# A graph layer ahead of two expert levels: the routing steps of the graph stage in another order, and x on GpSimd's queue

## The chip, the cores and the metric

The kernel runs on one core of a Trainium2 chip. TensorE multiplies matrices; VectorE (DVE in the profile), ScalarE (ACT) and GpSimd (POOL) work elementwise; SyncE (SP) issues most transfers. Each engine takes its own instructions strictly in program order, and engines wait for one another on semaphores. The metric is the device time of one execution in microseconds (us). Times in the text count from the first instruction of the profiled execution.

## The reference

x is 2048 x 256, adj 2048 x 2048, the first level has 4 experts, the second 8, each 256 to 1024 to 256, and each token goes to its two best.

```
def gnn(x, adj, W, b):
    dis = (adj.sum(axis=1) + 1e-8) ** -0.5
    return (dis[:, None] * adj * dis[None, :] @ x) @ W.T + b

def moe_level(x, Wr, W1, b1, W2, b2, k=2):
    probs = softmax(x @ Wr)
    dispatch = one_hot(top_k(probs, k)).sum(axis=-2)
    xm = x[:, :, None, :] * dispatch[..., None]
    h = relu(einsum('bsed,edf->bsef', xm, W1) + b1)
    y = einsum('bsef,efd->bsed', h, W2) + b2
    return sum(y * probs[..., None], axis=2)

x = x + gnn(layernorm(x), adj, ...)
x = x + moe_level(moe_level(layernorm(x), level 0), level 1)
```

## The kernel before

The 2048 tokens are 16 blocks of 128. In a **first stage** each block of adj is scaled, transposed on TensorE and kept in the large buffer `R` as two float16 parts (high and low), and `v`, the layernormed x times the graph weights, is made in two parts as well.

The **graph stage**, which the change is about, runs over four groups of four blocks. For a block, `product` on TensorE does 48 matmuls (16 pieces of adj, high by high, high by low, low by high) into one of two PSUM buffers `Y`. GpSimd has meanwhile added the bias to that block of x (`xb`, L880; one of two buffers, x coming from DRAM into `xin`). DVE then makes x1 (`yout`, L1156: product times scale plus `xb`), its mean and variance (L1159 to L1163), GpSimd the power -0.5 of the variance (`rstd`, L886), and DVE the normed block `xr` (L1170). x1 goes to DRAM by SP.

The rest is routing. TensorE transposes `xr` (`route_t_pe`, L449), ScalarE copies the transpose out of PSUM (L457), and TensorE multiplies it by the router weights: the logits (`route_logits_pe`, L464). With the logits of all four blocks, DVE and ScalarE make the softmax and the two best experts (`route_picks_dve`, L500 to L532; `disp` marks the picks, L529). From the marks TensorE makes each token's place in its expert's list (`route_pos_pe`, the position sums, L477 to L480), and DVE the row numbers (`route_slots_dve`, `slot`, L539 to L551). ScalarE and DVE pack each block's rows in two float16 parts (`pack_act` L569, `pack_dve` L576), and GpSimd scatters them to the DRAM buffer `arena`, two indirect transfers a block (`scatter_pool`, L587). A second thread of the stage prepares the weights of one expert a group: SP loads W1 and W2 (1 MB each, `w_load`), ScalarE squares them (`w_square`, L322), TensorE sums the squares over partitions (`w_sum`, L332), DVE makes the scale (`w_scale`, L345 to L352), ScalarE the high part (`w_high`, L366), DVE the low part (`w_low`, L373).

The order on each engine is written out by hand in the functions `group_gnn` (`group` on TensorE and ScalarE), called by `in_groups` for each group with `new` (it has products) and `old` (there is a group before it whose routing is to be ended), and once more with `new` false for what is left. Two groups are written out, the other two are turns of a loop.

Once all rows are scattered, the **tile stage** of level 0 fetches rows of an expert 256 at a time (the ids and a transposing load, L664 and L665) and runs the two layers (L1404, L1418). A **middle stage** gathers the results and routes again, then come the tiles of level 1 and the output.

## Time and profile before

| | us |
|---|---|
| median of three runs | 865.05 (860.99 to 867.36) |
| time of the profiled execution | 861.48 |
| its span, first to last instruction | 859.7 |
| busy in the span: TensorE, DVE, ScalarE, GpSimd | 691.2, 511.7, 439.7, 268.5 |

The time of an execution and the span of its trace differ by 1.8 us, which lie outside the first and last instruction. Busy times are sums over stages with different limits, so what a stage waits for is read in its own timeline. The page's mean granted clock of TensorE over the whole span is 0.884 of full speed.

### The profile page before, as it was taken

How to read it: one execution, taken by the hardware profiler on the slowest of the kernel's cores; microseconds unless marked ns; L12 is line 12 of the kernel's file. 1: busy time of each engine (PE TensorE's matmuls, PEld its weight loads, DVE VectorE, ACT ScalarE, POOL GpSimd, SP SyncE). 2: the span in 40 equal slices, each digit the busy share in tenths (PEclk: the TensorE clock that was granted, in tenths of full speed). 3: DMA queues.
4: the chain of work that ended last, by engine and by line, in shares of the span. 5: the costliest groups of instructions: out<-in, count | busy, mean ns of one | idle time of the engine just before them, and what ended most of it. 6: DMA issues, size and time to landing. Idle time of an engine off the chain costs nothing. (4 is left out here: it accounts for less than half of the span.)

```text
span 859.7 us, 21087 instructions
## 1 busy us (share of the span) xinstructions
PE 691.2 (80%) x5784; PEld 594.9 (69%) x5785; DVE 511.7 (60%) x1263; ACT 439.7 (51%) x740; POOL 268.5 (31%) x429
## 2 busy tenths in 40 slices
PE   5667599869508999999999586149999999999951
PEld 3556388758506888888888455148888888888840
DVE  4899846565473677776555378627774444444418
ACT  5888625324334788886444032148875444444510
POOL 4555311345450232223222125701332223222210
PEclk9998899879657999999999755579999999999985
DMA  8766154444233354442210512464522212112426
GB/s 273 231 220 211 34 154 138 122 148 133 105 111 89 104 146 148 144 146 55 57 50 26 182 63 74 156 178 130 146 64 51 49 49 55 49 49 49 136 86 234
DMA packets 107391, 99.88 MB, mean 116 GB/s; under 512 B 67009, under 2 KB 93058, under 8 KB 105090
## 3 DMA queue, kind: packets, MB, share of 16 engines
q1 hardware_dynamic: 97618, 75.45, 30.4%
q0 software_dynamic: 7296, 19.97, 6.5%
q10 hardware_dynamic: 2416, 3.70, 1.5%
q8 instruction: 32, 0.52, 0.3%
q14 instruction: 29, 0.24, 0.1%
HBM read 60.25 MB, written 30.47 MB: 106 GB/s over the span
## 5 line engine op out<-in xcount | busy, mean ns | idle before, releaser
L1029 ACT ACTIVATE U<-Z,tprm 128x256 f32<-128x256 f32 x352 | 178.4, 557 | 197.0 <-PE Z L1406 151.6
L1404 PE MATMUL Z<-xT,R 128*128 128x256 f16 x704 | 193.8, 275 | 41.1 <-DMA xT<-arena 39.7
L1215 DVE TENSOR_TENSOR rows<-U 128x512 f16<-128x512 f32 x176 | 122.0, 693 | 122.1 <-ACT U L1035 118.8
L1418 PE MATMUL Y<-R,U 128*128 x704 | 191.9, 273 | 2.3 <-DVE yout L1190 2.3
L1405 PE MATMUL Z<-xT,R 128*128 128x256 f16 x704 | 193.7, 275 | 0.0
L1406 PE MATMUL Z<-xT,R 128*128 128x256 f16 x704 | 193.7, 275 | 0.0
L1419 PE MATMUL Y<-R,U 128*128 x704 | 191.9, 273 | 0.0
L1420 PE MATMUL Y<-R,rows 128*128 x704 | 191.9, 273 | 0.0
L919 POOL DMA_INDIRECT ys<-yout,yid x88 | 86.1, 978 | 330.8 <-DVE yout L1190 301.0
L1404 PEld LDWEIGHTS Z<-xT,R 128*128 x704 | 70.2, 100 | 53.8 <-issue 44.7
L1348 PE MATMUL Y<-U,R 128*128 128x256 f16 x256 | 73.4, 287 | 3.8 <-DVE U L1134 3.8
L1418 PEld LDWEIGHTS Y<-R,U 128*128 128x128 f16 x704 | 68.9, 98 | 10.9 <-issue 2.9
L1406 PEld LDWEIGHTS Z<-xT,R 128*128 x704 | 69.5, 99 | 8.9
L1405 PEld LDWEIGHTS Z<-xT,R 128*128 x704 | 69.5, 99 | 8.0
L1419 PEld LDWEIGHTS Y<-R,U 128*128 128x128 f16 x704 | 68.9, 98 | 8.0
L1420 PEld LDWEIGHTS Y<-R,rows 128*128 128x128 f16 x704 | 68.9, 98 | 7.9
L1349 PE MATMUL Y<-U,R 128*128 128x256 f16 x256 | 73.5, 287 | 0.0
L1350 PE MATMUL Y<-U,R 128*128 128x256 f16 x256 | 73.1, 286 | 0.0
L1213 DVE CAST U<-U 128x512 f16<-128x512 f32 x88 | 37.7, 428 | 43.2 <-ACT U L1029 43.0
L373 DVE SCALAR_TENSOR_TENSOR R<-stage,wscl,R 128x2048 f32 (+1 forms) x24 | 56.1, 2349 | 10.1 <-ACT R L366 9.9
L587 POOL DMA_INDIRECT arena<-rows,slot x40 | 45.4, 1136 | 51.2 <-DVE rows L578 38.7
L457 ACT ACTIVATE xT<-PX 128x256 f32<-128x256 f32 x32 | 12.2, 381 | 93.5 <-PE PX L449 93.5
(225 smaller groups left out, 1088.4 us busy)
## 6 DMA issues: line engine op xcount, KB each, us to landing
stage<-in_L_ffn_W_dram SPq DMA_DIRECT2D x24, 1024.0 KB, 5.9
stage<-in_adj_dram SPq DMA_DIRECT2D x8, 1024.0 KB, 5.9
U<-in_adj_dram SPq DMA_DIRECT2D x8, 1024.0 KB, 5.6
R<-ys SPq DMA_DIRECT2D x16, 512.0 KB, 6.8
yout<-in_x_dram SPq DMA_DIRECT2D x32, 128.0 KB, 2.3
pad_rows<-zeros SPq DMA_DIRECT2D x8, 256.0 KB, 5.1
x_dram<-yout SPq DMA_DIRECT2D x16, 128.0 KB, 2.2
R<-x_dram SPq DMA_DIRECT2D x1, 2048.0 KB, 10.1
```

What stands on the lines that cost most here:

```text
L919: pool.indirect_dma_start(ys[l], bass.IndirectOffsetOnAxis(ap=yid[:, h, i:i + 1], axis=0), yout[:, h, i, :], None).then_inc(y_sent[h], 16)
L1029: act.activation(hid[:, c, :], Z[:, c, :], ACT.Relu, bias=tprm[:, h, 2 + c:3 + c], scale=tprm[:, h, 0:1]).then_inc(hid_made, 1)
L1215: dve.tensor_tensor(hid_lo[:, h, 2 * q:2 * q + 2, :], hid[:, 2 * q:2 * q + 2, :], hid_hi[:, h, 2 * q:2 * q + 2, :], ALU.subtract).then_inc ...
L1348: pe.matmul(Y[:, b % 2, :], hi, v[:, j, 0, :], start=(j == 0), stop=False)
L1349: pe.matmul(Y[:, b % 2, :], hi, v[:, j, 1, :], start=False, stop=False)
L1350: ins = pe.matmul(Y[:, b % 2, :], lo, v[:, j, 0, :], start=False, stop=(j == NB - 1))
L1404: pe.matmul(Z[:, c, :], hi, xT[:, h, k, :], start=(k == 0), stop=False)
L1405: pe.matmul(Z[:, c, :], hi, xT[:, h, KD + k, :], start=False, stop=False)
L1406: ins = pe.matmul(Z[:, c, :], lo, xT[:, h, k, :], start=False, stop=(k == KD - 1))
L1418: pe.matmul(Y[:, i, :], hid_hi[:, h, c, block], hi, start=(c == 0), stop=False)
L1419: pe.matmul(Y[:, i, :], hid_hi[:, h, c, block], lo, start=False, stop=False)
L1420: ins = pe.matmul(Y[:, i, :], hid_lo[:, h, c, block], hi, start=False, stop=(c == FC - 1))
```

## The change

It rewrites the order of the graph stage; the arithmetic stays as it is.

- On TensorE `product` calls `routing()` after half of its matmuls. The logits of the block before the last stand there, and in the fourth product of a group the position sums of the group before. The transposes stay behind the product.
- Logits and position sums of odd groups go to PSUM banks of their own (`p_logs`, `p_poss`), so a group waits for the group before the last.
- DVE makes the picks ahead of the third block and the slots ahead of the fourth; a block's pack goes between its variance and `xr`; scale and low parts of the weights are spread over the first two blocks.
- ScalarE's high parts and squares, and SP's two weight loads, are spread one a block.
- x, but for its first two blocks, is fetched by GpSimd behind the add that frees the buffer.
- Rows of groups after the first have buffers of their own in parts of `R` that the products have done with, and the scatters of a group are moved to the blocks of the next but one.
- All four groups are written out, without a loop.

```diff
-        p_log = Zq[:, 0, 0:GB * EM].rearrange("p (b e) -> p b e", b=GB)
-        p_pos = Zq[:, 1, 0:GB * EM].rearrange("p (b e) -> p b e", b=GB)
+        p_logs = [Zq[:, 2 * i, 0:GB * EM].rearrange("p (b e) -> p b e", b=GB) for i in range(2)]
+        p_poss = [Zq[:, 2 * i + 1, 0:GB * EM].rearrange("p (b e) -> p b e", b=GB) for i in range(2)]
...
-            if some(g):
-                pe.wait_ge(logits_shifted, g)
+            if g + l > 1:
...
-            if some(2 * g):
-                pe.wait_ge(slots_made, 2 * g)
+            if g + l > 1:
+                pe.wait_ge(slots_made, 2 * (g - 1 + l))
...
+                here = p_poss[g % 2][:, b, 0:E]
...
-            for b in range(GB):
-                if l == 0 and some(2 * 16 * g):
-                    dve.wait_ge(rows_sent[b], 2 * 16 * g)
...
+            G = q // GB - NG * l
+            if l == 0 and G > 0:
+                return R[:, (NG + 1 - G) * WSLOT:(NG + 2 - G) * WSLOT][:, b * 2 * RW:(b + 1) * 2 * RW].rearrange("p (r w) -> p r w", r=2)
+            return rows[:, b] if G == 0 else rows_1[:, G - 1, b]
...
-            elif some((q - b) * 8):
-                act.wait_ge(rows_sent[b], (q - b) * 8)
+            elif q >= GB:
+                act.wait_ge(graph_summed, q - b + GB)
...
-                    sp.wait_ge(xn_made, NB)
-                    if some(q - 1):
-                        sp.wait_ge(bias_added, q - 1)
-                    sp.nop(nofuse=True)
-                    sp.dma_start(xin[:, b % 2, :], x[at((NB - GB - GB * g + b) * P, P), :]).then_inc(x_loaded[b % 2], 16)
+                    if q < 2:
+                        sp.wait_ge(xn_made, NB)
+                        sp.dma_start(xin[:, b, :], x[at((NB - GB + b) * P, P), :]).then_inc(x_loaded[b], 16)
                     if b:
                         store_x1(g * GB + b - 1, g, b - 1)
-                    if b == 1:
-                        w_load(sp, *turn_gnn(g))
-                    if isinstance(g, int):
-                        store_pad_rows(EM // 2 * g + b)
+                    if b == 1 or b == 2:
+                        w_load(sp, *turn_gnn(g), ms=(b - 1,))
+                    if b >= 2:
+                        store_pad_rows(2 * g + b - 2)
...
+                        if q < 2:
+                            pool.wait_ge(x_loaded[b], ring(NB + q, b))
+                        else:
+                            pool.wait_ge(x_fetched[b % 2], q // 2 * 16)
...
-                    if old and b == GB - 1:
-                        for b2 in range(2):
-                            scatter_pool(pool, 0, g - 1, q - b - GB + b2, b2)
+                        if q + 2 < NB:
+                            after = (q + 2) // GB, (q + 2) % GB
+                            pool.wait_ge(bias_added, q + 1)
+                            pool.dma_start(xin[:, b % 2, :], x[at((NB - GB - GB * after[0] + after[1]) * P, P), :]).then_inc(x_fetched[b % 2], 16)
...
-                    if b == 0 and (not isinstance(g, int) or g >= 2):
-
-                        for b2 in range(2, GB):
-                            scatter_pool(pool, 0, g - 2, g * GB - 2 * GB + b2, b2)
+                    if old and b == GB - 1:
+                        scatter_pool(pool, 0, g - 1, q - b - GB, 0)
+                    if g >= 2 and b < GB - 1:
+                        scatter_pool(pool, 0, g - 2, (g - 2) * GB + b + 1, b + 1)
                 if not new:
-                    for b2 in range(2, GB):
+                    for b2 in range(1, GB):
                         scatter_pool(pool, 0, g - 1, g * GB - GB + b2, b2)
...
-            in_groups(pool, group_gnn, 2)
+            in_groups(pool, group_gnn, NG)
...
+            def group_gnn(g, new, old):
+                for b in range(GB):
+                    q = g * GB + b
+                    if old and b == (2 if new else 1):
+                        route_exp_act(act, 0, g - 1)
+                    if not new and b == 0:
+                        route_copy_act(act, q - 1, GB - 1)
+                    if old:
+                        pack_act(act, 0, q - GB, b)
+                    if new and q >= 1:
+                        route_copy_act(act, q - 1, (b - 1) % GB)
+                    if old and new and b < 2:
+                        w_high(act, *turn_gnn(g - 1), ms=(b,))
+                    if new and b >= 2:
+                        w_square(act, *turn_gnn(g), ms=(b - 2,))
+
+            in_groups(act, group_gnn, NG)
...
-                    if old and not new and b == GB - 1:
-                        w_scale(dve, "gnn", *turn_gnn(g - 1))
-                    if old and not new and b == 0:
+                    if old and new and b == 2:
                         route_picks_dve(dve, 0, g - 1, NB - GB * g)
-                    if old:
-                        pack_dve(dve, 0, q - GB, b, (NB - GB + GB + b) - GB * g)
-                    if old and new and b == 0:
-                        w_scale(dve, "gnn", *turn_gnn(g - 1))
+                    if old and new and b == 3:
+                        route_slots_dve(dve, 0, g - 1)
...
+                    if not new and b == 1:
+                        route_picks_dve(dve, 0, g - 1, NB - GB * g)
+                    if old:
+                        pack_dve(dve, 0, q - GB, b, (NB - GB + GB + b) - GB * g)
+                    if new:
...
-                    if old and new and b == 1:
-                        route_picks_dve(dve, 0, g - 1, NB - GB * g)
-                    if old and b == (2 if new else 0):
+                    if old and b == (0 if new else 3):
+                        w_scale(dve, "gnn", *turn_gnn(g - 1))
+                    if old and new and b < 2:
+                        w_low(dve, *turn_gnn(g - 1), ms=(b,))
+                    if not new and b == 1:
                         route_slots_dve(dve, 0, g - 1)
-                    if old and new and b == 0:
-                        w_low(dve, *turn_gnn(g - 1))
...
+            in_groups(dve, group_gnn, NG)
...
-            def product(g, b):
...
+                    if j == NB // 2:
+                        routing()
...
+            def group_gnn(g, new, old):
+                for b in range(GB):
+                    q = g * GB + b
+
+                    def routing():
+                        if old or b >= 2:
+                            route_logits_pe(pe, 0, g if b >= 2 else g - 1, q - 2, (b - 2) % GB)
+                        if old and b == 3:
+                            route_pos_pe(pe, 0, g - 1)
+
+                    if new:
+                        product(g, b, routing)
+                    if old and new and b == 0:
+                        w_sum(pe, "gnn", *turn_gnn(g - 1))
+                    if (new or b == 0) and (old or b):
+                        route_t_pe(pe, q - 1, (b - 1) % GB)
+                    if not new and b < 2:
+                        route_logits_pe(pe, 0, g - 1, q - 2, (b - 2) % GB)
+                    if not new and b == 1:
+                        route_pos_pe(pe, 0, g - 1)
+                    if not new and b == 3:
+                        w_sum(pe, "gnn", *turn_gnn(g - 1))
...
+            in_groups(pe, group_gnn, NG)
```

TensorE in the second group, from the third product on, before: transposes (L449), logits (L464) and position sums (L477, L480) all stand behind the whole product, and the fourth product behind the position sums.

```order
L1349 MATMUL Y<-U,R 128x256
L1350 MATMUL Y<-U,R 128x256
L449 MATMUL PX<-ident,xr 128x128 x2
L464 MATMUL Z<-wr,xT 128x4 x2
L477 MATMUL Z<-tot,ones 128x4
L480 MATMUL Z<-disp,before 128x4
```

The same engine after, in the middle of the fourth product (L1366 to L1368); L465 are logits, L479 and L482 position sums:

```order
L1366 MATMUL Y<-U,R 128x256
L1367 MATMUL Y<-U,R 128x256
L1368 MATMUL Y<-U,R 128x256
L465 MATMUL Z<-wr,xT 128x4 x2
L479 MATMUL Z<-tot,ones 128x4
L482 MATMUL Z<-disp,before 128x4
```

The position sums have moved by half a product, behind 24 matmuls of the fourth; 24 more follow them.

DVE in the second group before, from `xr` of the first block (L1170) to the picks of the group before (from L500); both low parts (L373) come ahead of the second block's x1 (L1156):

```order
L1170 TENSOR_SCALAR xr<-yout,mv,rstd 128x256
L373 SCALAR_TENSOR_TENSOR R<-stage,wscl,R 128x2048
L373 SCALAR_TENSOR_TENSOR R<-stage,wscl,R 128x8x256
L576 SCALAR_TENSOR_TENSOR rows<-xr,lv,rows 128x2x256
L578 COPY rows<-ids 128x2
L1156 SCALAR_TENSOR_TENSOR yout<-Y,gscale,xT 128x256
L1159 BN_STATS stat<-yout 128x6
L1161 BN_AGGR mv<-stat 128x2
L1163 TENSOR_SCALAR vare<-mv 128x1
L1170 TENSOR_SCALAR xr<-yout,mv,rstd 128x256
L500 TENSOR_REDUCE rs<-Z 128x4
```

After, from the scale's last step (L353) to the picks (from L503); the low parts are L374, the pack L579 and L581, `xr` L1186:

```order
L353 TENSOR_SCALAR wscl<-winv 128x2
L374 SCALAR_TENSOR_TENSOR R<-stage,wscl,R 128x2048
L1167 SCALAR_TENSOR_TENSOR yout<-Y,gscale,xT 128x256
L1170 BN_STATS stat<-yout 128x6
L1172 BN_AGGR mv<-stat 128x2
L1174 TENSOR_SCALAR vare<-mv 128x1
L579 SCALAR_TENSOR_TENSOR rows<-xr,lv,rows 128x2x256
L581 COPY rows<-ids 128x2
L1186 TENSOR_SCALAR xr<-yout,mv,rstd 128x256
L374 SCALAR_TENSOR_TENSOR R<-stage,wscl,R 128x8x256
L503 TENSOR_REDUCE rs<-Z 128x4
```

One low part has gone behind the second block, the pack between variance and `xr`, and a group's first low part now follows the scale at once.

GpSimd at the third group's first block before: the add (L880), the power (L886) and four scatters (L587) ahead of the next add; the other rows are the loop's.

```order
L880 TENSOR_TENSOR xT<-yout,bB 128x256
L885 REGISTER_ALU
L886 TENSOR_TENSOR rstd<-vare,half 128x1
L582 ISA
L583 REGISTER_ALU
L587 DMA arena<-rows,slot 9728x514 x2
L583 REGISTER_ALU
L587 DMA arena<-rows,slot 9728x514 x2
L880 TENSOR_TENSOR xT<-yout,bB 128x256
```

After (add L884, x load L888, power L891, scatters L590):

```order
L884 TENSOR_TENSOR xT<-yout,bB 128x256
L888 DMA yout<-in_x_dram 128x256
L891 TENSOR_TENSOR rstd<-vare,half 128x1
L590 DMA arena<-rows,slot 9728x514 x2
L884 TENSOR_TENSOR xT<-yout,bB 128x256
L888 DMA yout<-in_x_dram 128x256
L891 TENSOR_TENSOR rstd<-vare,half 128x1
L590 DMA arena<-rows,slot 9728x514 x2
```

Each of the group's blocks now has two scatters behind its power, and an x load between add and power. Behind the last power there are 16 scatters.

## Rows read from the trace of the kernel before

**Rows 1.** Busy table: stretch, busy us (and count) by engine, clock, DMA share, GB/s:
```profile
106.30:229.10 122.80, 104.16 (x903) 90.44 (x904) 72.07 (x219) 41.87 (x61) 40.29 (x48) 0.87 0.43 133
```

**Rows 2.** Timeline of TensorE, graph stage: start, us, operation, [idle <-releaser].
```profile
136.14 0.50 PE L332 MATMUL PT<-wstat,ones 128*128 128x1 f32 x4
...
137.12 0.27 PE L1348 MATMUL Y<-U,R 128*128 128x256 f16 x1
...
142.36 0.38 PE L449 MATMUL PX<-ident,xr 128*128 128x128 f32 x2
...
142.94 0.27 PE L1348 MATMUL Y<-U,R 128*128 128x256 f16 x1
...
166.57 0.50 PE L332 MATMUL PT<-wstat,ones 128*128 128x1 f32 x4
...
183.84 0.66 PE L449 MATMUL PX<-ident,xr 128*128 128x128 f32 x2 [4.66 <-issue]
...
187.78 0.19 PE L477 MATMUL Z<-tot,ones 128*128 128x4 f16 x1 [2.64 <-DVE disp L529]
...
201.02 0.50 PE L332 MATMUL PT<-wstat,ones 128*128 128x1 f32 x4
```

**Rows 3.** Timeline of TensorE, first stage.
```profile
47.88 0.44 PE L1307 MATMUL PX<-ident,yout 128*128 128x128 f32 x2 [2.05 <-DVE yout L1093]
```

**Rows 4.** Busy table of the stretch around it.
```profile
45.00:54.00 9.00, 6.09 (x35) 5.15 (x34) 8.24 (x17) 6.91 (x12) 6.05 (x6) 0.81 0.63 231
```

**Rows 5.** Timeline of DVE, graph stage.
```profile
136.68 0.16 DVE L345 TENSOR_SCALAR wnorm<-PT 128x2 f32<-128x2 f32 x1 [0.30 <-PE PT L332]
...
137.89 0.17 DVE L352 TENSOR_SCALAR wscl<-winv 128x2 f32<-128x2 f32 x1
...
148.61 0.17 DVE L500 TENSOR_REDUCE rs<-Z 128x4 f32<-128x16 f32 x1
...
152.79 0.18 DVE L529 TENSOR_TENSOR disp<-rt 128x16 f16<-128x16 f32 x1
...
161.05 0.48 DVE L1156 SCALAR_TENSOR_TENSOR yout<-Y,gscale,xT 128x256 f32<-128x256 f32 x1 [0.49 <-PE Y L1350]
...
162.32 0.15 DVE L1163 TENSOR_SCALAR vare<-mv 128x1 f32<-128x1 f32 x1
...
166.45 0.81 DVE L1170 TENSOR_SCALAR xr<-yout,mv,rstd 128x256 f32<-128x256 f32 x1 [3.97 <-POOL rstd L886]
...
172.02 0.41 DVE L1170 TENSOR_SCALAR xr<-yout,mv,rstd 128x256 f32<-128x256 f32 x1 [0.66 <-POOL rstd L886]
```

**Rows 6.** Groups by line and shape, 106.3 to 261.8: busy us, mean ns | idle.
```profile
L587 POOL DMA_INDIRECT arena<-rows,slot x32 | 37.5, 1173 | 20.9 <-DVE rows L578 10.5 <-issue 8.0 <-DVE rows L576 2.1
...
L373 DVE SCALAR_TENSOR_TENSOR R<-stage,wscl,R 128x2048 f32 x4 | 9.2, 2350 | 0.1
...
L366 ACT ACTIVATE R<-stage,wscl 128x2048 f32 x4 | 7.8, 1994 | 2.6 <-DVE wscl L352 2.6
```

**Rows 7.** Timeline of GpSimd, graph stage and its tail.
```profile
173.71 1.97 POOL L587 DMA_INDIRECT arena<-rows,slot  x1 [0.31 <-issue]
...
179.24 0.73 POOL L880 TENSOR_TENSOR xT<-yout,bB 128x256 f32<-128x256 f32 x1
...
232.26 0.57 POOL L886 TENSOR_TENSOR rstd<-vare,half 128x1 f32<-128x1 f32 x1
...
251.84 0.96 POOL L587 DMA_INDIRECT arena<-rows,slot  x1 [0.30 <-issue]
...
253.11 2.54 POOL L587 DMA_INDIRECT arena<-rows,slot  x1 [0.30 <-DVE prm L438]
```

**Rows 8.** Timeline of SP's queue and TensorE, start of the tiles.
```profile
257.74 0.43 SPq L664 DMA_DIRECT2D xid<-arena  x1
...
261.85 0.39 PE L1404 MATMUL Z<-xT,R 128*128 128x256 f16 x1 [19.13 <-DMA xT<-arena]
```

**Rows 9.** DMA issues on the page: count, KB each, us to landing.
```profile
stage<-in_L_ffn_W_dram SPq DMA_DIRECT2D x24, 1024.0 KB, 5.9
```

More of the change, by code:

```diff
@@ L150, in bass_gnn_moe @@
         cpick = sb("cpick", [P, EM])
-        slot = [sb("slot0", [P, 1, GB, 2], I32), sb("slot1", [P, NG, GB, 2], I32)]
+        slot = [sb(f"slot{l}", [P, NG, GB, 2], I32) for l in range(2)]
         cnt = sb("cnt", [1, 8, EM])
@@ L268, in bass_gnn_moe @@
         x_loaded = [sem(f"x_loaded{h}") for h in range(2)]
+        x_fetched = [sem(f"x_fetched{h}") for h in range(2)]
         adj_loaded = [sem(f"adj_loaded{h}") for h in range(4)]
@@ new lines, in group_gnn @@
+            def group_gnn(g, new, old):
+                for b in range(GB):
+                    q = g * GB + b
[6 more added lines that the diff above has]
+                        product(g, b, routing)
+                    if old and new and b == 0:
+                        w_sum(pe, "gnn", *turn_gnn(g - 1))
[7 more added lines that the diff above has]
+                        w_sum(pe, "gnn", *turn_gnn(g - 1))
@@ new lines, in group_mid @@
+            def group_mid(g, new, old):
+                G = g + NG
+                if new:
+                    if g == 0:
+                        pe.wait_ge(cb_loaded, 2 * GB * 16)
+                    pe.wait_ge(coef_kept, 1)
+                for b in range(GB):
+                    q = G * GB + b
+                    if new:
+                        pe.wait_ge(xr_made, q - 1)
+                        pe.matmul(Y[:, b % 2, :], cT_all[CW * b:CW * (b + 1), g * P:(g + 1) * P], CB[CW * b:CW * (b + 1), :], start=True, stop=True).then_inc(corr_made, 1)
+                    if b == 0 and old:
+                        route_t_pe(pe, q - 1, GB - 1)
+                        route_logits_pe(pe, 1, G - 1, q - 2, GB - 2)
+                        if not new:
+                            route_logits_pe(pe, 1, G - 1, q - 1, GB - 1)
+                    if b == 1:
+                        if new:
+                            route_t_pe(pe, q - 1, 0)
+                        if new and old:
+                            route_logits_pe(pe, 1, G - 1, q - 2, GB - 1)
+                    if b >= 2 and new:
+                        route_t_pe(pe, q - 1, b - 1)
+                        route_logits_pe(pe, 1, G, q - 2, b - 2)
+                    if b == 2 and old:
+                        route_pos_pe(pe, 1, G - 1)
@@ L1470, in _ @@
             peaks_pe(pe, 2, 2)
[L1471 removed]
+            in_groups(pe, group_mid, NG)
             count(1)
```

95 lines of the change are left out of this document (26 added, 69 removed).

## The prediction

> **What bounds the kernel now.** I read the busy table of the stretches first, then TensorE's timeline in the graph stage, then those of DVE and GpSimd. In the stretch of the graph products TensorE is busy 104 of 122.8 us at a mean granted clock of 0.87 [rows 1], and between its end and the first expert tile at 261.85 [rows 8] it has next to nothing. No engine is full: the stage is a chain of waits.
>
> At full clock a product takes 142.36 - 137.12 = 5.24 us, and the transposes and logits behind it 142.94 - 142.36 = 0.58: 5.82 a block, 23.3 a group of four [rows 2]. What a group really takes is seen by the weight sums behind its first product. They stand at 136.14, 166.57 and 201.02: 30.4 and 34.5 us [rows 2]. In the third group TensorE idles 4.66 us ahead of the transposes of its second block and 2.64 more ahead of the position sums [rows 2], which wait for the picks on DVE; the fourth product, queued behind both, needs neither. Such idling also halves the clock: in the first stage a wait of 2.05 us [rows 3] lies in a stretch whose mean clock is 0.81 over 9 us [rows 4], so 9 x 0.19 = 1.7 us of matmul time are lost.
>
> **The change part by part.** Up to 136.14 nothing on TensorE's path is moved but half a microsecond of logits, so I lay the new order out from there with the durations of the rows. I call the groups 1 to 4 and the blocks 0 to 15, in the order in which they are run.
>
> *Logits and position sums later, banks in turn.* The position sums of group 1 now stand in the middle of block 7's product instead of ahead of it. TensorE does the weight sums (to 136.50), transposes, two products with their logits (0.22 + 2 x 5.82), half of the next (2.62) and its logits, and is at the position sums at 151.3. The cover gained is half a product, some 3 us; the transposes of block 5 keep their place, and lose their wait only if DVE comes earlier.
>
> *What DVE has done by then.* Its new order is: block 4, weight scale, low part of W1, block 5, low part of W2, picks. A block takes 162.32 + 0.15 - 161.05 = 1.42 us from x1 to the variance; then comes GpSimd's power, 0.66 of waiting, which the pack now fills to about 0.75; then xr, 0.41, or 0.81 where GpSimd's add runs beside it, as in groups 1 and 2 [rows 5]. So 2.6 or 3.0. The scale takes 137.89 + 0.17 - 136.68 = 1.4, the picks up to disp 152.79 + 0.18 - 148.61 = 4.36 [rows 5], a low part 2.35, ScalarE's high part 1.99 [rows 6]. The high part ran beside block 4 before; now the low part follows the scale at once, and DVE waits the high part out, 2 us a group. From 136.25: 3.0 + 1.4 + 2.0 + 2.35 + 3.0 + 2.35 + 4.36 = 18.4, so the picks are there at 154.7. Block 5's xr comes at 148, as its product 6 ends: the first wait is gone. The second stays, 3.3 us in the middle of a product. Since 2.05 halved the clock [rows 3, 4], I charge 1.7. Position sums 0.4, half product 2.6, clock 1.7, transposes and the next product with logits 5.8: group 3's first product ends at 165.2, against 166.6.
>
> *Group 3, and x on GpSimd's queue.* The same DVE steps with the cheap xr are 17.6 us: picks at 182.9, x1 of block 10 at 183.1. Here GpSimd enters. From now on it has two scatters behind each power, and the next add of x stands behind them. A scatter is 0.96 and 0.30 of issue, 1.26; the add is 0.73, the power 0.57 [rows 7]. Block 10: variance 184.5, power 185.1, scatters 187.7, add 188.4. Only now can x1 of block 11 start, and a turn later (1.42 + 0.65 + 2.53 + 0.73 = 5.35) that of block 12, at 193.8. TensorE, with its clock loss, ends block 12's product at 193.4: the clock is covered here, and GpSimd is late instead. Before, this point was 201.02.
>
> *Group 4.* 193.8 + 17.5 = 211.3 for the picks, x1 of block 14 at 211.5, variance 212.9, power 213.6, scatters 216.1, add 216.8, x1 of block 15 at 216.9, its power ends at 219.0. Before, it ended at 232.83 [rows 7]: 13.8 us saved.
>
> *The tail.* Behind that power GpSimd has 16 scatters, for blocks 8 to 15; before it had 4, a wait for the slots, and 8. 16 x 1.265 = 20.2, so 239.2. The slots of group 4 are there some 11 us after x1 (xr 2.6, transposes, copy and logits 1.5, picks 4.4, pack and slots 2), when eight of the 16 are still to come: no wait. Before, the last scatter ended at 255.65, 1.6 us of which were stretch beside a low part: 2.54 for 0.96 [rows 7]. The way from there to the tile loads, 257.74, and to the tile at 261.85 [rows 8] is kept: 6.2. First tile at 245.4 instead of 261.85: **-16.5 us**, of which only 2.7 come from the tail.
>
> *The x loads on GpSimd.* 14 loads leave SP for GpSimd, between add and power. The trace has no such row. From below: SP's issue of a small load, 0.43 [rows 8]; from above: the longest indirect DMA, 2.54 [rows 7]. The time from add to variance, 1.42 + 0.1, covers it up to 1.5 us. I take 1.0, nearest to the undisturbed scatter: nothing. At 2.54 each block with scatters would lose 1.0, eight of them 8 us. It isn't a gain in the sum either, as no wait for x is on the path laid out.
>
> *Weight work spread, own row buffers.* A weight load takes 5.9 us to land [rows 9]; it is asked for when its low part is done and squared one to two products later, under which it lies. If it came 3 us late, ScalarE would be held in group 2 to 4 and the next pack with it, but DVE waits for a product there: nothing. The wait for sent rows that goes away isn't among the waits above: nothing. The groups written out in full drop register and branch instructions, on engines with slack: nothing, at most 1 us of gain.
>
> *A rule against this change.* One scatter took 1.97 us [rows 7] while a low part ran, twice the undisturbed 0.96. The Trainium skill, page "SBUF — State Buffer", section "Who interferes with whom", has a DVE instruction with two SBUF inputs and a GpSimd instruction that reads SBUF keep each other out for a whole instruction, and it lets DMAs issued from GpSimd starve behind DVE while those of the other queues don't. The row agrees for scatters. By that rule the x loads that meet a low part, two a group, could take up to 2.35 us more, and the sum would be the same, since the next power waits for a block that DVE does only after that low part.
>
> **Sum.** 861.48, the profiled execution's own time (859.7 of it span), less 16.5 is 845. The median of the three runs, 865.05, lies 3.6 higher; on its footing it is 848.5. The result will be a median: I say **848**.
>
> **Rivals.**
> *Everything finds its cover.* If neither the high part nor the picks kept anyone waiting, a group would cost 23.3 + 0.4 + 0.4 = 24.1 and the last product end at 136 + 2 x 24.1 + 17.8 = 202; power 2.3 later, 20.2 of scatters, 6.2: first tile at 231, -31, 834 by the median. For it: DVE's own work of a group is 4 x 2.6 + 1.4 + 4.7 + 4.5 + 1 = 22 us. Against: low part and picks stand in a fixed order behind ScalarE. Chance 0.10.
>
> *GpSimd is dearer than these rows, or the wait longer.* With scatters at 1.6 us, between the mean of 1.17 [rows 6] with its issue and the stretched 1.97, the tail's sixteen cost 5.4 more and the three waits behind scatters 0.7 each: 7.5. With loads at 2.54 it is 8. With position sums that wait 3 us longer in each of three groups, 9. Each leaves about -8: 857. Chance 0.16.
>
> *The x load chokes GpSimd: slower.* Its place is the turn add, load, power, scatters: 0.73 + 0.57 + 2.53 and some 0.1 without the load, against 5.82 a block on TensorE. Above 1.9 us a load GpSimd sets the pace, and each further microsecond is paid up to 13 times. To eat 16.5 and 8.7 more it must cost 1.9 + 25/13 = 3.8 us: 874. Against: the dearest DMA issue of GpSimd is 2.54. Chance 0.05.
>
> That the change doesn't do what it says is half in the sum: the wait for the picks is moved by half a product and stays.
>
> **Numbers.** Forecast 0.69, full cover 0.10, dear GpSimd or longer waits 0.16, slower 0.05. The forecast's own range: 2.5 us less without clock loss and dear xr, 3 to 5 more with stretched scatters, and the runs' spread: 842 to 854. The whole range goes on towards the full cover and to the dear GpSimd: **837 to 858**. A measurement of this kernel tells a change from none at about 1%, 8.7 us, so faster means below 856.4: full cover, forecast and a quarter of the dear case, 0.83; within 1%, the rest of it, 0.12; slower 0.05.
>
> **What would show it.** In the changed trace: no idle ahead of the transposes of a group's second block; one wait of 2 to 4 us a group ahead of the position sums, inside a product, ended by disp; DVE idle some 2 us ahead of the first low part, ended by ScalarE; x1 of blocks 11, 12 and 15 released by GpSimd's add; x loads of about 1 us on GpSimd; 16 scatters in a row at 1.26 after the last power; first tile near 245. I am wrong if the wait at the position sums is over 5 us, if a load costs GpSimd over 2, or if the tail's scatters wait for slots.

## The result and the profile after

The median of 20 runs is **859.46 us** (857.64 to 861.90), that of 20 runs of the kernel before 867.00 (860.99 to 869.11): a ratio of 0.9923 (95% interval 0.9910 to 0.9936), which is 5.5 to 7.8 us of 867. Forecast were 848, on a footing of 865.05, and a range from 837 to 858: 17 us less were forecast, and under half of that came (7.5). The profiled execution took 859.35 with a span of 857.5 (before: 861.48 and 859.7).

The first expert tile starts at 255.59, before at 261.85 [rows 8]: **-6.3 us** in the graph stage, where -16.5 was forecast. Executions start their first block up to 3 us apart, so from here on I count the first tile from x1 of the first block: 142.0, 142.3 and 141.8 in three profiles of the changed kernel, 148.2, 148.7 and 148.9 in three of the kernel before.

TensorE in the third group, to be held against [rows 2]: the wait of 4.66 at the transposes is down to 0.50, that at the position sums (L479) stands inside the fourth product as 2.55, and a new one of 0.66 is ahead of the logits (L465), for which ScalarE copies the transpose behind the exponential of the picks and a pack. The weight sums (L333) stand behind a group's first product: in the third group at 166.63, in the fourth at 197.47; before, 166.57 and 201.02.

```profile
166.63 0.50 PE L333 MATMUL PT<-wstat,ones 128*128 128x1 f32 x4
...
179.34 0.44 PE L450 MATMUL PX<-ident,xr 128*128 128x128 f32 x2 [0.50 <-DVE xr L1186]
...
183.06 0.61 PE L465 MATMUL Z<-wr,xT 128*128 128x4 f32 x4 [0.66 <-ACT xT L458]
...
186.22 0.18 PE L479 MATMUL Z<-tot,ones 128*128 128x4 f16 x1 [2.55 <-DVE disp L532]
...
191.64 0.38 PE L450 MATMUL PX<-ident,xr 128*128 128x128 f32 x2
...
197.47 0.50 PE L333 MATMUL PT<-wstat,ones 128*128 128x1 f32 x4
...
255.59 0.39 PE L1439 MATMUL Z<-xT,R 128*128 128x256 f16 x1 [19.92 <-DMA xT<-arena]
```

The half product behind the position sums runs from the end of the last of them, 186.75, to the transposes at 191.64: 4.9 us where 2.62 were reckoned. The stretch shown, which takes in the last position sums too, has a granted clock of 0.50.

```profile
186.50:191.60 5.10, 5.10 (x34) 3.67 (x32) 3.15 (x14) 0.00 (x0) 3.08 (x3) 0.50 0.81 239
```

DVE in the same group, with x1 of block 4 ahead and of block 15 behind, to be held against [rows 5]: x1 (L1167), variance (L1174), pack (L579), `xr` (L1186), the low parts (L374), the first and the marking step of the picks (L503, L532). The low part waits 2.14 for ScalarE; x1 of block 8 at 167.47, of block 11 at 192.51 and of block 12 at 198.51 wait for GpSimd's add.

```profile
136.28 0.48 DVE L1167 SCALAR_TENSOR_TENSOR yout<-Y,gscale,xT 128x256 f32<-128x256 f32 x1 [2.89 <-PE Y L1368]
...
167.47 0.48 DVE L1167 SCALAR_TENSOR_TENSOR yout<-Y,gscale,xT 128x256 f32<-128x256 f32 x1 [3.10 <-POOL xT L884]
...
168.75 0.15 DVE L1174 TENSOR_SCALAR vare<-mv 128x1 f32<-128x1 f32 x1
...
168.82 0.74 DVE L579 SCALAR_TENSOR_TENSOR R<-xr,lv,R 128x512 f16<-128x512 f32 x1
...
170.03 0.41 DVE L1186 TENSOR_SCALAR xr<-yout,mv,rstd 128x256 f32<-128x256 f32 x1 [0.39 <-POOL rstd L891]
...
173.99 2.35 DVE L374 SCALAR_TENSOR_TENSOR R<-stage,wscl,R 128x2048 f16<-128x2048 f32 x1 [2.14 <-ACT R L367]
...
181.47 0.16 DVE L503 TENSOR_REDUCE rs<-Z 128x4 f32<-128x16 f32 x1
...
185.99 0.17 DVE L532 TENSOR_TENSOR disp<-rt 128x16 f16<-128x16 f32 x1
...
186.50 0.48 DVE L1167 SCALAR_TENSOR_TENSOR yout<-Y,gscale,xT 128x256 f32<-128x256 f32 x1
...
192.51 0.48 DVE L1167 SCALAR_TENSOR_TENSOR yout<-Y,gscale,xT 128x256 f32<-128x256 f32 x1 [2.12 <-POOL xT L884]
...
198.51 0.48 DVE L1167 SCALAR_TENSOR_TENSOR yout<-Y,gscale,xT 128x256 f32<-128x256 f32 x1 [3.03 <-POOL xT L884]
...
223.56 0.48 DVE L1167 SCALAR_TENSOR_TENSOR yout<-Y,gscale,xT 128x256 f32<-128x256 f32 x1 [2.11 <-POOL xT L884]
```

GpSimd between blocks 11 and 12, to be held against [rows 7]: add, x load (L888), power (L891), two scatters, next add. One turn is 197.68 - 191.69 = 5.99 us. The power takes 1.00, before 0.57.

```profile
191.69 0.73 POOL L884 TENSOR_TENSOR xT<-yout,bB 128x256 f32<-128x256 f32 x1
...
192.71 0.59 POOL L888 DMA_DIRECT2D yout<-in_x_dram  x1 [0.30 <-POOL xT L884]
...
194.03 1.00 POOL L891 TENSOR_TENSOR rstd<-vare,half 128x1 f32<-128x1 f32 x1 [0.73 <-DVE vare L1174]
...
195.22 1.17 POOL L590 DMA_INDIRECT arena<-R,slot  x1 [0.19 <-issue]
...
196.69 0.97 POOL L590 DMA_INDIRECT arena<-R,slot  x1 [0.31 <-issue]
...
197.68 0.73 POOL L884 TENSOR_TENSOR xT<-yout,bB 128x256 f32<-128x256 f32 x1
```

The tail: the last power ends at 226.08, 16 scatters follow, and the last ends at 249.54, three of them stretched, to 1.42, 2.64 and 1.95.

```profile
225.07 1.01 POOL L891 TENSOR_TENSOR rstd<-vare,half 128x1 f32<-128x1 f32 x1 [1.60 <-DVE vare L1174]
...
226.26 1.16 POOL L590 DMA_INDIRECT arena<-R,slot  x1 [0.19 <-issue]
...
236.59 1.42 POOL L590 DMA_INDIRECT arena<-R,slot  x1 [0.30 <-DVE R L579]
...
244.64 2.64 POOL L590 DMA_INDIRECT arena<-R,slot  x1 [0.30 <-DVE prm L439]
...
247.59 1.95 POOL L590 DMA_INDIRECT arena<-R,slot  x1 [0.30 <-issue]
```

### The profile page after: what moved, and what is told of

The parts are those of the page before. It is cut to its first block and busy times, and to the rows that moved or that the text cites. A ratio compares the mean times of both kernels' runs of the same rounds, so it can differ in the third digit from the quotient of the medians.

```text
span 857.5 us, 20573 instructions
## 1 busy us (share of the span) xinstructions
PE 694.0 (81%) x5784; PEld 596.2 (70%) x5785; DVE 511.4 (60%) x1263; ACT 439.2 (51%) x740; POOL 282.1 (33%) x443
## 5 line engine op out<-in xcount | busy, mean ns | idle before, releaser
L1366 PE MATMUL Y<-U,R 128*128 128x256 f16 x256 | 73.8, 288 | 3.8 <-DVE U L1149 3.8
L1368 PE MATMUL Y<-U,R 128*128 128x256 f16 x256 | 73.8, 288 | 0.0
L374 DVE SCALAR_TENSOR_TENSOR R<-stage,wscl,R 128x2048 f16<-128x2048 f32 (+1 forms) x24 | 56.3, 2350 | 16.4 <-ACT R L367 16.4
L367 ACT ACTIVATE R<-stage,wscl 128x2048 f16<-128x2048 f32 (+1 forms) x24 | 47.8, 1998 | 23.4 <-DVE wscl L353 12.9
L590 POOL DMA_INDIRECT arena<-R,slot x48 | 52.0, 1084 | 21.3 <-issue 11.9
```

What stands on the lines that cost most here:

```text
L1366: pe.matmul(Y[:, b % 2, :], hi, v[:, j, 0, :], start=(j == 0), stop=False)
L1368: ins = pe.matmul(Y[:, b % 2, :], lo, v[:, j, 0, :], start=False, stop=(j == NB - 1))
```

## Experiments

All times of runs are medians; ratios are to the kernel before on the same chip. "First tile" is from x1 of the first block, and gains in it are against the 142.0 of the first profile, unless another is named; the three profiles of the changed kernel lie 0.4 apart.

**The changed kernel and the kernel before again.**

> The changed kernel itself, a second time. In its first profile the graph stage's first expert tile came 6.3 us earlier than before (255.59 for 261.85), but only 2.1 us of that were left at the end, since TensorE's clock stayed low for longer at the start of the second level's tiles (562 to 582). If that loss is a matter of chance, the time from first tile to end, 601.9 us in the first profile, comes out shorter here, nearer to the 597.9 of before, while the first tile stays within 1 us of 255.6. If the change itself causes it, both come out as in the first profile. Time 859.5, within 2.

> The kernel before, a second time. Four profiles of the changed kernel and its variants needed 601 to 602 us from the first expert tile to the end, the only one of before 597.9, and its time, 861.5, lay well under the median of 866 to 867. If the second half of the program costs both kernels the same, this profile has about 602 us there, with the first tile again near 261.9 or a little later, and the 6.3 us of the graph stage are the whole gain. If the change costs some 4 us behind the graph stage, it has 598 again.

> The kernel before once more, for a profile from the same chip as the three runs beside it. Profiles so far: 597.9 and 598.2 us from the first expert tile to the end before the change, 601.9 and 602.3 after it, but not from one chip. If the second half really costs the changed kernel 4 us more, this one has 598 and the next 602; if that was the chip, both have the same.

> The changed kernel beside the kernel before on one chip: first tile some 6.5 us earlier, counted from x1 of the first block (142.1 for 148.5). From there to the end 602 if the change itself costs 4 us there, the same as the kernel before beside it if the chip did.

Measured: after_again 860.06, ratio 0.9924 (0.9895 to 0.9954), first tile 142.3, and 602.3 us from there to the end; before_again 862.63, 148.7 and 598.2; then, on one chip, before_same 863.08, 148.9 and 597.7; after_same 856.51, ratio 0.9934 (0.9909 to 0.9960), 141.8 and 598.2. So the change does not always cost 4 us behind the graph stage: the same program has them in two profiles and not in the third. Nor do the medians show such a cost: on the chips of after_again and after_same those of the kernel before and the changed one lie 6.2 and 6.3 us apart (866.22 and 860.06, 862.85 and 856.51), about what the first tile gains. Most of the 4 lie at the start of the second level's tiles. Four microseconds about a pause of 2.11 us of TensorE, first of the first profile, then of after_same, with stretch, busy times and, before the last two columns, the clock:

```profile
574.00:578.00 4.00, 4.00 (x24) 2.89 (x23) 2.30 (x8) 2.82 (x5) 0.54 (x4) 0.59 0.01 1
```

```profile
572.00:576.00 4.00, 4.00 (x39) 3.58 (x37) 2.52 (x8) 3.72 (x6) 1.02 (x4) 1.00 0.16 34
```

In the one the mean clock behind the pause is 0.59, in the other it stayed at 1.00. What decides it was not found.

**x1 and GpSimd's adds.** The add of x and its load go one block ahead of the power:

```diff
-                    if new:
...
-                        pool.tensor_tensor(xb[:, b % 2, :], xin[:, b % 2, :], bB[:, :], ALU.add).then_inc(bias_added, 1)
...
+                    if new and q == 0:
+                        add_bias(0)
+                    if new and q + 1 < NB:
+                        add_bias(q + 1)
```

`add_bias(q)` holds the add and the load of the lines removed.

> Only GpSimd's order is changed: the add of x (and the x load behind it) stands one block ahead, before the power of the block, so no scatter stands between a power and the add that the next x1 needs. Theory 1 (the two scatters behind each power hold x1 of blocks 8, 11, 12 and 15, which miss 0.85, 2.1, 1.1 and 1.0 us by it): x1 of block 8 comes 0.85 earlier, of 12 some 1.9, of 15 some 2.9, and the first tile is near 252.7, the time 856.5. Rival (the adds only fill time in which DVE or TensorE would be late anyway): x1 of block 12 less than 0.7 earlier, the first tile less than 1 us.

Measured: 857.79, ratio 0.9907 (0.9879 to 0.9935), first tile 140.9, a gain of 1.1. The rival holds, but for 0.1 us at the first tile: x1 of block 12 comes 0.5 us earlier, where the theory had 1.9, and x1 of blocks 11 and 12 no longer waits for GpSimd, but for TensorE, about as long.

```profile
193.54 0.48 DVE L1173 SCALAR_TENSOR_TENSOR yout<-Y,gscale,xT 128x256 f32<-128x256 f32 x1 [1.65 <-PE Y L1374]
...
199.76 0.48 DVE L1173 SCALAR_TENSOR_TENSOR yout<-Y,gscale,xT 128x256 f32<-128x256 f32 x1 [3.24 <-PE Y L1374]
```

**The order of low part and picks.**

```diff
                         route_picks_dve(dve, 0, g - 1, NB - GB * g)
+                        w_low(dve, *turn_gnn(g - 1), ms=(1,))
...
-                    if old and new and b < 2:
-                        w_low(dve, *turn_gnn(g - 1), ms=(b,))
+                    if old and new and b == 0:
+                        w_low(dve, *turn_gnn(g - 1), ms=(0,))
```

> Only DVE's order is changed: the second low part of a group stands behind the picks instead of ahead of them. The picks come 2.35 us earlier, and TensorE's wait at the position sums (2.2 to 2.6) and at the logits ahead (0.67) should go. Theory 2 (DVE's own chain from x1 of a group's first block to x1 of its third sets the pace; the position sums are only where it shows): x1 of the third block is where it was, TensorE waits instead for the transposes of the third block, some 3 us, and a group gains under 1.5 us: first tile 252 to 255, time 856 to 859. Rival (the wait inside a product with its clock loss is the price): each of three groups gains the 2.9 us of waits and 2.5 of clock: first tile near 240, time 844.

Measured: 860.46, ratio 0.9920 (0.9893 to 0.9946), first tile 141.6, a gain of 0.4, no more than the profiles differ by. The theory holds in its mechanism (the time is 1.5 us above its range of 856 to 859): the wait at the position sums shrinks to 0.87 in the second group (1.82 in the next two), and 2.68 us appear at the transposes of the third block.

```profile
154.32 0.18 PE L479 MATMUL Z<-tot,ones 128*128 128x4 f16 x1 [0.87 <-DVE disp L532]
...
160.14 0.33 PE L450 MATMUL PX<-ident,xr 128*128 128x128 f32 x1 [2.68 <-DVE xr L1187]
```

**The pack's place.**

```diff
+                    if new and old:
+                        pack_dve(dve, 0, q - GB, b, (NB - GB + GB + b) - GB * g)
                     if new:
                         dve.wait_ge(graph_summed, q + 1)
...
-                    if old:
+                    if not new:
                         pack_dve(dve, 0, q - GB, b, (NB - GB + GB + b) - GB * g)
```

> Only DVE's order is changed: a block's pack (L579, L581) stands ahead of its x1, as before the change, and not between variance and xr. Theory 3 (the power went from 0.56 to 0.99 us because it runs beside the pack): the power is 0.56 to 0.60 again in every group; GpSimd's turn of 6.0 us falls to 5.6, DVE's steps of the second and third block grow by some 0.5 each, and the first tile stays within 2 us of 255.6. Rival (the power is slower for another reason, such as the rows in R or the x load ahead of it): it stays at 0.99.

Measured: 859.04, ratio 0.9925 (0.9896 to 0.9953), first tile 140.4. Every power is 0.56 or 0.57 again, so it was the pack beside it that stretched it, as the theory has it. The run both, below, agrees: there the pack has its place between variance and `xr`, and the power takes 0.58 in blocks 11 and 12, where it begins after the pack has ended.

```profile
169.33 0.57 POOL L891 TENSOR_TENSOR rstd<-vare,half 128x1 f32<-128x1 f32 x1 [0.73 <-DVE vare L1176]
```

**x back on SP's queue.**

```diff
+                    else:
+                        sp.wait_ge(bias_added, q - 1)
+                        sp.dma_start(xin[:, b % 2, :], x[at((NB - GB - GB * g + b) * P, P), :]).then_inc(x_fetched[b % 2], 16)
...
-                            pool.dma_start(xin[:, b % 2, :], x[at((NB - GB - GB * after[0] + after[1]) * P, P), :]).then_inc(x_fetched[b % 2], 16)
```

> One part of the change undone: x is fetched by SP again, at the head of each block as before, the rest as in the changed kernel. Theory (the x loads were no cost and no gain, as predicted): first tile within 1 us of the changed kernel's 119.4 us behind x1 of the fifth block. Rival (the loads take GpSimd 0.9 us each and it is GpSimd that holds x1 of blocks 8, 11, 12, 15): 1 to 2 us earlier. Second rival (on SP x stands behind the stores of x1, and adds waited 2 to 3 us for it in the kernel before): adds of the second and fourth block of a group wait for the load and the first tile is 2 to 6 us later.

Measured: 856.21, ratio 0.9925 (0.9900 to 0.9951), first tile 141.2. The theory holds, within the 0.6 to 1.0 us between this profile and those of the changed kernel: 0.55 lie in the second group, where the half product took 3.85 us instead of 4.9, and from x1 of block 8 to that of block 15, where it is GpSimd's add that holds x1, nothing is won (30.95 and 25.04 us, in the changed kernel 31.04 and 25.05). The second rival's waits came, but where they cost nothing: in the second group adds wait up to 3.21 us for x, and of the x1 only that of block 7 waits for it, 1.44; from block 8 on no add does.

**TensorE's waits filled.**

```diff
+                    def fill(n):
+                        for i in range(n):
+                            pe.matmul(Zq[:, 2 * ((g - 1) % 2) + 1, 256:512], R[:, at((NB - GB + b - GB * g) * ATB, P)], v[:, 0, 0, :],
+                                      start=True, stop=True)
...
+                        if new and old and b == 3:
+                            fill(6)
                         if old or b >= 2:
...
                         if old and b == 3:
+                            fill(22)
                             route_pos_pe(pe, 0, g - 1)
```

> The changed kernel with 28 matmuls of 128x256 more in the middle of a group's fourth product, 6 ahead of the logits and 22 ahead of the position sums, into a part of a PSUM bank that nobody reads: they fill the waits of 0.67 and 2.2 to 2.6 us and nothing else. Theory (the clock that falls in these waits is part of the price: the half product behind them took 5.1 us where one at full clock takes 2.6): the granted clock stays at 1.0 there, the half product takes 2.6 to 2.8, x1 of the ninth block comes some 2.4 earlier, and the first tile 4 to 7 us earlier over three groups: 135 to 138 behind x1 of the first block, time 853 to 856. Rival (GpSimd's add or DVE is late right behind, so the clock costs little): less than 2 us.

Measured: 855.79, ratio 0.9923 (0.9898 to 0.9948), first tile 140.6, a gain of 1.2 on the 141.8 from the same chip. The clock stayed at 1.00 where it was 0.50, so the half product takes 2.8 us with all, in the third group from 185.47 to the transposes at 188.27:

```profile
185.00:188.00 3.00, 3.00 (x38) 2.58 (x38) 2.35 (x8) 0.00 (x0) 1.04 (x2) 1.00 1.04 345
```

but the rival holds, and the gain lies in the second group alone: x1 of block 12 still waits for GpSimd's add, though its product is done at 194.15 (the weight sums behind it, L333), 3.1 us ahead of x1 instead of 1.0. From x1 of block 8 to that of block 12 it is 197.26 - 166.27 = 30.99 us, in the changed kernel 198.51 - 167.47 = 31.04. TensorE first, then DVE:

```profile
194.15 0.50 PE L333 MATMUL PT<-wstat,ones 128*128 128x1 f32 x4
```

```profile
166.27 0.48 DVE L1167 SCALAR_TENSOR_TENSOR yout<-Y,gscale,xT 128x256 f32<-128x256 f32 x1 [3.10 <-POOL xT L884]
...
191.26 0.48 DVE L1167 SCALAR_TENSOR_TENSOR yout<-Y,gscale,xT 128x256 f32<-128x256 f32 x1 [2.12 <-POOL xT L884]
...
197.26 0.48 DVE L1167 SCALAR_TENSOR_TENSOR yout<-Y,gscale,xT 128x256 f32<-128x256 f32 x1 [3.04 <-POOL xT L884]
```

**Both at once, and with the pack.** The edits of add_ahead and filler together; then those and that of pack_early.

> The two single edits together: the add of x one block ahead, and the matmuls that fill TensorE's waits in the middle of a group's fourth product. Alone they brought 1.2 to 1.4 us each. Theory (behind the picks two ways lead to the next group's first x1, TensorE's one and a half products at the fallen clock and GpSimd's two turns of 6.0 us, and each covers the other): together they bring more than their sum, groups of 28 instead of 31, and the first tile 5 to 8 us earlier (134 to 137 behind x1 of the first block, for 141.9), time 848 to 852. Rival (a third wait, on DVE, is as late as these two): no more than the sum, 2.5 us, first tile at 139 or later.

> The same with the pack ahead of x1 as before the change, so that the power runs beside nothing and takes 0.56 us instead of 0.99. Theory (with TensorE at full clock and GpSimd out of the way DVE's chain from x1 of a group's first block to the picks is all that is left, and there the pack costs 0.9 us and the shorter power gives 0.4 back): a group is 0.3 to 1 us longer than with the pack beside the power, the first tile 0 to 2 us later than in the run beside it. Rival (the 1.6 us that the pack alone brought stay): 1 to 2 us earlier.

Measured: both 850.55, ratio 0.9859 (0.9841 to 0.9877), first tile 135.2: a gain of 6.8 for two edits that bring 1.1 and 1.2 alone. Block 8 to 12 is 193.58 - 165.41 = 28.17, and what is left of a wait there is 1.29 for the product. both_pack 854.35, ratio 0.9904 (0.9877 to 0.9930), first tile 136.3, 1.1 later: the pack's 1.6 us of gain turn into a loss. Of the 3.8 us between the two medians, the profiles show only this 1.1 in the graph stage.

```profile
165.41 0.48 DVE L1173 SCALAR_TENSOR_TENSOR yout<-Y,gscale,xT 128x256 f32<-128x256 f32 x1 [2.02 <-PE Y L1374]
...
184.38 0.48 DVE L1173 SCALAR_TENSOR_TENSOR yout<-Y,gscale,xT 128x256 f32<-128x256 f32 x1
...
188.28 0.48 DVE L1173 SCALAR_TENSOR_TENSOR yout<-Y,gscale,xT 128x256 f32<-128x256 f32 x1
...
193.58 0.48 DVE L1173 SCALAR_TENSOR_TENSOR yout<-Y,gscale,xT 128x256 f32<-128x256 f32 x1 [1.29 <-PE Y L1374]
```

**Without the low parts of three experts.** For experts 1 to 3 one column of 2048 is made, the rest is left out.

```diff
+                if l == 0 and n > 0:
+                    hi, lo, src = (a[:, 0:1] if m == 0 else a[:, 0, 0:1] for a in (hi, lo, src))
```

> The changed kernel, but the low parts of the weights of experts 1 to 3 of level 0 are made for one column of 2048 only (the rest of them is left out); expert 0 keeps its low part, so the second group is as in the changed kernel. The waits for the high parts stay. Theory (DVE's chain is the pace of a group): in the third and fourth group the picks come 4.4 us earlier, TensorE's wait at the position sums goes, and these groups take 25 to 27 us instead of 31; without the low parts beside the last scatters the tail loses another 2.7: first tile near 242 to 246. Rival (GpSimd or TensorE take over as the bound at once): groups three and four over 29 us, first tile over 249.

Measured: 848.44, ratio 0.9827 (0.9792 to 0.9862), first tile 131.8. The third group goes from 31.0 to 194.66 - 167.37 = 27.3, the wait at the position sums is 0.47 there, and of the last scatters one is stretched, to 1.42, where there were three: the tail from the last power's end to the last scatter's is 20.8 us instead of 23.5. The 27.3 is 0.3 us over the theory's bounds of 25 to 27 and far from the rival's 29. From x1 of block 8 to the end of the picks it is 14.9 us instead of 18.7, and the group is shorter by just that: so the pace is DVE's chain as far as the picks, and behind it the two turns of GpSimd, which stay (x1 of blocks 11 and 12 still waits 2.12 and 3.04 for the add). Another 1.1 us of the first tile's 10.2 come in the second group, which is the changed kernel's, step by step: its half product took 3.84 us instead of 4.9, behind a wait of 2.21 as before.

```profile
182.37 0.18 PE L481 MATMUL Z<-tot,ones 128*128 128x4 f16 x1 [0.47 <-DVE disp L534]
```

**A version made from this.** Weight work a group ahead, and the add of x one block ahead as in add_ahead (lines added; those that they replace are left out):

```diff
+                    if b < 2:
+                        w_load(sp, *turn_gnn(g), ms=(b,))
...
+                    if old and b == 0:
+                        w_high(act, *turn_gnn(g - 1), ms=(1,))
+                    if new and (b == 1 or b == 2):
+                        w_square(act, *turn_gnn(g), ms=(b - 1,))
+                    if new and b == 3:
+                        w_high(act, *turn_gnn(g), ms=(0,))
...
+                    if new and b == 3:
+                        w_scale(dve, "gnn", *turn_gnn(g))
...
+                    if new and b == 3:
+                        w_low(dve, *turn_gnn(g), ms=(0,))
+                    if old and new and b == 0:
+                        w_low(dve, *turn_gnn(g - 1), ms=(1,))
...
+                    if new and b == 3:
+                        w_sum(pe, "gnn", *turn_gnn(g))
```

The scale stands ahead of x1 of the group's fourth block, the low parts behind `xr`; the last second low part stands ahead of the last picks in v2, behind the last slots in v3.

> A version made from the theory that DVE's chain in a group's first two blocks (two blocks of 3.3, scale 1.5, a wait of 2.1 for the high part, two low parts, picks 4.4: 18.9 us) sets the pace: an expert's weight work is moved one group ahead and spread so that no low part stands ahead of the picks (loads in a group's first two blocks, squares in the second and third, sums behind the fourth product, scale and first low part in the fourth, second low part in the next group's first block), and the add of x stands one block ahead. DVE then has some 24.3 us of work a group and no wait for ScalarE, TensorE 24.1. Theory: groups of 24 to 26 us instead of 31, no wait over 1 us at the position sums, the last scatters no longer stretched by low parts, first tile 232 to 240, time 837 to 845. Rival (GpSimd's scatters, two behind each power, or contention with DVE set the pace next): groups of 28 or more, first tile over 246.

> The version with the weight work a group ahead, with one edit: the second low part of the last expert stands behind the last slots instead of ahead of the last picks, which waited for it and for ScalarE's high part (the last disp came 11.4 us behind xr of the last block, 7.3 in the changed kernel). Theory: the last picks come 3 to 4 us earlier, the eight scatters of the last group no longer wait for slots, and the first tile is near 239 (124.5 behind x1 of the first block, for 128.2): time 839 to 840. Rival (the scatters in their row, or their stretch beside the moved low part, set the end): under 1.5 us.

Measured: v2 **842.77**, ratio 0.9768 (0.9740 to 0.9797), first tile 128.2; v3 842.58, 0.9768 (0.9730 to 0.9807), 127.8. v2 beats both kernels: its groups take 24.6 and 26.0 us, as its theory has it, and the time is in its range. Three of its points missed: the waits at the position sums are 1.14 and 1.30 where none over 1 was forecast, the first tile came at 242.6 instead of 232 to 240, and low parts still stretched two of the last scatters, to 1.90 and 2.28. v3's last picks came 2.7 us earlier from x1 of the first block, and the last scatter only 0.5: its rival holds. The wait of 2.23 for the slots is gone, but the low part moved behind them stretched a scatter to 2.93, and x1 of block 15 came 1.0 later, behind a half product at a clock of 0.62 (4.5 us, in v2 2.8 at 1.00).

```profile
138.14 0.47 DVE L1178 SCALAR_TENSOR_TENSOR yout<-Y,gscale,xT 128x256 f32<-128x256 f32 x1
...
162.78 0.48 DVE L1178 SCALAR_TENSOR_TENSOR yout<-Y,gscale,xT 128x256 f32<-128x256 f32 x1
...
188.76 0.47 DVE L1178 SCALAR_TENSOR_TENSOR yout<-Y,gscale,xT 128x256 f32<-128x256 f32 x1
```

## Why the prediction was wrong

The direction was right, the size was not: the first tile came 10.2 us later than forecast (255.59 for 245.4). Both paths that it laid out were there, and each step on them but the last was too short. Four terms of the sum failed: the wait for the power beside the pack, at 0.75 us instead of 1.13; GpSimd's turn, at 5.35 instead of 6.0; the loss of clock, at 1.7 a wait instead of 2.3; and the tail, where no scatter was to be stretched and three were, by 3.1 in all. The rows below make up the 10.2. The rest of the 11.5 us between 848 and the measured median is no more than the footing was off: 865.05 lay 2.0 under the median of the twenty runs.

| stretch | forecast | measured |
|---|---|---|
| x1 of block 4 to x1 of block 8 | 28.95 | 31.2 |
| x1 of block 8 to x1 of block 12 | 28.6 | 31.0 |
| x1 of block 12 to x1 of block 15 | 23.1 | 25.05 |
| x1 of block 15 to its power's end | 2.1 | 2.5 |
| the 16 scatters | 20.2 | 23.5 |
| last scatter to first tile | 6.2 | 6.1 |

- *What DVE has done by then.* Forecast 17.6 us for a group's first two blocks, weights and picks; in the third group it was 186.16 - 167.47 = 18.7. The failed term here is "the pack now fills the power's wait, to about 0.75": from the variance's end, 168.75 + 0.15, to `xr` it is 1.13, because the pack stretched the power that it was to hide. Two blocks make 0.75 of it; the picks, 4.7 for 4.36, another 0.3. The waits for the high part (2.14 for 2.0) were as forecast. In the second group the sum gave 154.7 and the picks were ready at 155.2. Of the 2.25 us by which that group was reckoned too short, 0.5 are these picks, 0.6 the clock and 0.8 GpSimd's add (both below), the rest the position sums and the next product.
- *Group 3, and x on GpSimd's queue.* The turn was reckoned at 5.35 (its terms add up to 5.33) and took 6.0: 0.43 more for the power, 0.2 for its first scatter, 1.17 for 0.96. That GpSimd is late from block 11 on was right. Missed was that it begins a group earlier: two scatters stand behind the power of block 7 already, and x1 of block 8 starts 0.84 us behind the weight sums that follow its product.
- *The clock.* Charged at 1.7 us a wait, it was 2.3: 4.9 for 2.6. In the second group that is on the path. The size is not fixed: the half product took 4.7 to 4.9 us in the nine groups of the three profiles of the changed kernel, and 3.84 in the second group of tiny_low. In the third the forecast had TensorE's path and GpSimd's end 0.4 us apart, and 1.0 it was, so that undoing either one brings little (add_ahead 1.1, filler 1.2), both together 6.8.
- *The tail.* 16 scatters in a row, as forecast, and none waited for slots; but three were stretched by 3.1 us in all, two beside the low parts of the last expert. The sum had taken a stretch like this out of the time before (2.54 for 0.96) and put none into the time after; tiny_low, where only the 1.42 is left, shows that the two go with the low parts.
- *The x loads.* 0.59 each, below the 1.0 taken, and no cost: right. The rival that they choke GpSimd is out.
- *The rest.* One wait of 2 to 4 us a group at the position sums, and next to none at the transposes of the second block: right (2.2 to 2.6; 0.5 to 0.7). The rival *GpSimd is dearer, or the wait longer* comes nearest, with 857: scatters were stretched and the turn was longer, though by the power, and no load was dear. Of the three signs of being wrong that it named none came: they watched for one dear step, not for a sum of small ones.

The power took 0.99 to 1.01 us beside the pack, 0.56 with the pack moved away. The Trainium skill, page "SBUF — State Buffer", section "Who interferes with whom", has a DVE instruction with two SBUF inputs and a GpSimd instruction that reads SBUF contend, and the trace agrees: the pack reads `xr` and the high part. The prediction had weighed this rule for scatters and x loads only.

The stretch costs 0.4 us a block. Moving the pack away made GpSimd's turn shorter (6.00 from x1 of block 11 to that of block 12, 5.57 in that run) and lost 1.1 us where only DVE's chain was left. Not all of the 1.6 us that it brought alone is shown to be its own: 1.3 lie in the second group, where GpSimd's turn from block 7 to block 8 was 0.71 shorter, but x1 of block 7 also came 0.62 earlier, as the half product took 3.8 us instead of 4.9. It did so in tiny_low as well, with the pack in its place.

## What to carry to other kernels

Lay out a group as paths from mark to mark, one for each engine, and where two end within a microsecond, expect little from mending one: mend both, or move the work that stands ahead of both. Work put into a wait is not free if it runs beside the very instruction that is waited for; price that instruction from a row in which it has such a neighbour. A stretch that is taken out of the time before must be looked for in the new neighbours of the time after.

## What the runs showed of the hardware

A pause of 2.11 us at the same place of the program was followed by a clock of 0.59 in one execution and of 1.00 in another of the same program. From the first expert tile to the end 3.7 us lie between them: 2.7 in the second level's tiles up to the last product (263.1 and 260.4) and 0.9 in the middle stage (81.4 and 80.5). Of the 2.7, some 1.6 are the 4 us at 0.59; the other 1.1 lie ahead of the pause, where the tiles begin at a clock of 0.50 that lasts some 5 us in the one and 3 in the other (an estimate from the clock of stretches of 4 us). Shorter waits, too, go either way: one of 1.30 us at the position sums of v2 was followed by a clock of 1.00, one of 1.29 at the same place of v3, which differs only in where one low part stands, by 0.62. So a profile's time behind such a pause is compared only with several others. And 28 matmuls that nobody needs, in place of 0.66 and 2.55 us of waiting, kept the clock at 1.00 over the half product behind them, which took 2.8 us instead of 4.9.
